# Two of four key lists moved from the product-key lookup into the tail of the causal attention ahead of it

## The chip, the cores and the metric

One Trainium2 chip, one program on its 8 cores. Four cores share a batch row, each computes the row's first stages whole and stores a quarter of its tokens at the end. The metric is the device time of the slowest core in microseconds, the median over runs.

## What is computed

The kernel chains four blocks. The change lies at the seam of the second block's attention (a1 here) and its feed-forward part (f1), a product-key memory. Cut to what matters (the layout in heads and the clamps are left out):

```python
# a1: causal attention of 16 heads of 8, keys and queries rotated, per batch row of 1024 tokens
o = softmax(causal(q @ k.T * 8 ** -0.5)) @ v
y = o @ wo + bo
# f1: per token 8 heads; batch-normed queries against 2 x 32 keys per head
sim = bn(x @ w_q) . keys                  # tokens x 16 lists of 32
top, idx = top_k(sim, 8)                  # both halves of each head
comb = top[half 0][:, None] + top[half 1][None, :]      # 64 pair sums per head
sc8, pk = top_k(comb, 8)
w = softmax(sc8)                          # 8 heads x 8 experts of 1024
out = sum(w * gelu(x @ down[expert]) * up[expert])
```

f1 reads the normed input of the block, not the output of a1. Its similarities need only statistics that are ready before a1's attention, so its lists can be made at any time after them.

## The kernel before

Each engine has its own program; they meet in semaphores (named events) and in a barrier at the end of each stage.

**The attention** (class TiledAttention, `tiled` on TensorE, ScalarE and VectorE, `attention` on SyncE, `sieve` on GpSimd). a1 has 4 items (four heads each) of 10 packs of 4 probability tiles, 40 per item, numbered 0 to 159. A first pass writes scores to a ring of two double banks (`ring_use`, L815, L826 for the mask), and VectorE takes the row maxima (L1715, L1721), 21 uses per item (0 to 20), 84 in all. The last use of an item (L807) transposes the maxima; ScalarE (`high`, L1360) and VectorE (`low`, L1741) split them in two bf16 rows, and SyncE copies these into the queries (`max_rows`, L586). The second pass makes logits from the keys (`logits`, L848) in three banks in rotation, ScalarE their exponential (L1388), GpSimd zeroes the diagonal above (L2222), TensorE weighs the values (`weigh`, L879). The ring uses of item i+1 are issued between the logits of item i by the table `sent`. The last ring use is issued with logits number 106, so VectorE is through with the maxima in the third item's last third.

**Denominators.** The sum of a step's probabilities comes out as an extra row. For steps 0 to 2 SyncE gathers it (L599), VectorE inverts (`invert`, L1749), SyncE writes it to memory (L605) and spreads it back over 128 partitions (L613), and VectorE multiplies (`even`, L694). Step 3 goes by a product (L920), Ln and Exp on ScalarE (L1411, L1413) and a multiply (L1776). The projection (`post`, L913) waits for all of them.

**Statistics for f1** are computed in a1's first 21 ring uses; the last of them, the keys scaled and turned into one 128 x 512 matrix (`scaled_keys`, L1090), stands after ring use 20 of item 0, and TensorE waits for its copy (L1521) before the first logits.

**The lookup f1** has 1024 tokens in 4 pairs of tiles. For pair j:

- `similar` (L1122, L1123) makes a tile's 512 similarities in banks 4 and 5, ScalarE copies them (`lists`, L1534).
- VectorE makes the lists: `best_keys` (32 MAX8, L1977), `key_places` (32 index searches, L1984), `best_pairs` (16 MAX8 over 64 sums, L1990; the difference to the largest, L1992; 16 index searches, L1994), `selection` (L2010 to L2052: the softmax over eight and the codes of the chosen experts). GpSimd makes the pair sums (L2243) and doubles the places (L2247). ScalarE takes the exponential (`softened`, L1554).
- TensorE turns the lists so that tokens lie along the free axis (`turn_lists`, L1132), ScalarE and VectorE split the weights in three bf16 parts (`turned`, L1546 to L1549; `middle_part` and `low_part`, L2000, L2005).
- For each half v of the pair VectorE writes one-hot codes (`one_hots`, L2068 to L2073), TensorE spreads the weights over all experts (`spread`, L1149: 64 steps x 2 x 3 matmuls of 64 rows and 8 columns), VectorE weights the hidden layer with it (`weighted`, L2081).
- `up_product` (L1159) sums over experts in 16 passes.

The hidden layer is made once by 16 `down_product` (L1116) with a gelu on ScalarE each (L1539).

The order before, on VectorE: lists of pair 0 alone; then for each j the maxima and places of pair j+1 around the split of pair j, then its `weighted` (of j-1) and `one_hots`, then the rest of the lists of j+1. On TensorE: the similarities of tiles 0 to 3 between the down products, all 16 of them first, `turn_lists(j + 1)` in the middle of spread (j, 1), and up_product(j - 2) ahead of the spreads of j.

Of the kernel before, what the change touches and what calls it, by code (L numbers as in the profile page):

```python
# [42 lines left out]
CODES = KEY_HIGH * NK  # L43
LOWEST = -3.0e38
# [24 lines left out]
class TiledAttention:  # L69
# [145 lines left out]
def build(nc, w, out):  # L215
    with ExitStack() as ctx:
# [176 lines left out]
        raw = c.f32(2 * P).rearrange("p (x n) -> p x n", x=2)  # L393
        high = c.f32(P)
        at_lists = c.at
# [4 lines left out]
        assert at_lists <= ARENA - F1_WEIGHTS  # L400
# [12 lines left out]
        chosen = c.f32(2 * 384).rearrange("p (s y n) -> p s y n", s=2, y=3)  # L413
        at = c.bf16(2 * 256).rearrange("p (s x n) -> p s x n", s=2, x=2)
        wt = c.bf16(2 * 384).rearrange("p (s x n) -> p s x n", s=2, x=3)
        rest = c.f32(128)
# [286 lines left out]
        def _(pe):  # L703
# [85 lines left out]
            def tiled(a, e, B, between=None, sums_free=None):  # L789
# [305 lines left out]
            def statistics(k):  # L1095
# [11 lines left out]
            tiled(A1, ATT["a1"], B1, statistics)  # L1107
# [4 lines left out]
            def down_product(k):  # L1112
                if k >= 2:
                    pe.wait_ge(*PK["gd"](k - 1))
                b, n = divmod(k, SB)
                pe.matmul(bank[6 + k % 2], R["f1_down"][:, b, :], xnT[:, blk(n)], start=True, stop=True).then_inc(PK["hd"].sem, 1)  # L1116


            def similar(t):
                if t >= 2:  # L1120
                    pe.wait_ge(*PK["tm"](t - 1))
                pe.matmul(bank[4 + t % 2], hT[:, t * P:(t + 1) * P], wcomb, start=True, stop=False)  # L1122
                pe.matmul(bank[4 + t % 2], ones[:, :], keyb, start=False, stop=True).then_inc(PK["sim"].sem, 1)  # L1123


            def turn_lists(j):
# [4 lines left out]
                for y in range(3):  # L1131
                    mm = pe.transpose(bank[6][:, y * P:(y + 1) * P], chosen[:, j % 2, y, :], R["ident"][:, :])  # L1132
# [3 lines left out]
            def spread(j, v):  # L1136
# [3 lines left out]
                if i >= 2:  # L1140
                    pe.wait_ge(*PK["wg"](i - 1))
                for s in range(64):
                    if v == 1 and s == 32 and j + 1 < PAIRS:
                        turn_lists(j + 1)
# [17 lines left out]

            pe.wait_ge(*PQ["kb"](1))
            similar(0)
            similar(1)
            down_product(0)
            down_product(1)
            for k in range(2, SB * KEY_LOW):
                down_product(k)
                if k == 4:  # L1170
                    similar(2)
                if k == 5:
                    similar(3)
            pe.wait_ge(*PK["gd"](SB * KEY_LOW))
            turn_lists(0)
            for j in range(PAIRS):
                if j >= 2:
                    up_product(j - 2)
                if j + 2 < PAIRS:
                    similar(2 * j + 4)  # L1180
                    similar(2 * j + 5)
                for v in range(2):
                    spread(j, v)
            up_product(PAIRS - 2)
# [82 lines left out]
        def _(act):  # L1267
# [72 lines left out]
            def tiled(a, e, B, after_values=None, after_maxima=None):  # L1340
# [182 lines left out]

            barrier(act, "a1_prep")
# [855 lines left out]
```

## Time and profile before

| | us |
|---|---|
| median of 3 runs | 1350.05 (1344.82 to 1350.81) |
| profiled execution, its own time | 1358.56 |
| span of its slowest core (the one read here) | 1356.8 |
| spans of the 8 cores | 1332.8 to 1356.8 |
| busy: TensorE / VectorE / ScalarE / GpSimd | 1019.6 / 768.1 / 601.8 / 244.8 |
| VectorE's last row maximum in a1 | 912.3 |
| a1's projection starts / f1 starts / f1's last result | 956.4 / 966.1 / 1133.8 |

Times in rows count from the first instruction of the span. A row of a timeline merges like instructions that follow each other (x is their number); what stands in brackets is the idle time before the first, and who released it. "issue" is waiting for nothing that the profile shows. The profile gives TensorE's granted clock as a share of 2.4 GHz; it has two levels, 1.2 and 2.4.

### The profile page before, as it was taken

To read this page: it belongs to the slowest core of one execution; us is meant where nothing else is said; L and a number is where in the kernel's file an instruction comes from. 1 tells how busy PE (TensorE), PEld (TensorE's weight loads), DVE (VectorE), ACT (ScalarE), POOL (GpSimd) and SP (SyncE) were. 2 spreads that over 40 slices of the span, in tenths; PEclk is the share of its full clock that TensorE was granted. 3 is DMA by queue.
4 is the path that set the end of the run, shared out by engine and by line. 5 is a ranking of instruction groups with operands and counts; after the bars stand their busy time and mean duration, and the time that the engine had idled before them with its cause. 6 is when DMAs were issued, how large, how long until landed. Compare 5 with 4: busy or idle time off the path is not lost.

```text
span 1356.8 us, 25366 instructions; the slowest of 8 cores (1332.8 to 1356.8 us)
## 1 busy us (share of the span) xinstructions
PE 1019.6 (75%) x10126; PEld 551.4 (41%) x10126; DVE 768.1 (57%) x1540; ACT 601.8 (44%) x1450; POOL 244.8 (18%) x251
## 2 busy tenths in 40 slices
PE   5649895967958996795896589997855566497996
PEld 2336562335335333533632353222334453272333
DVE  2825440674755477475555566661499961566741
ACT  3325452455555455555545304667420002433675
POOL 4000022540620054062003001224020004000001
PEclk8769897978979898897988667889875557795998
DMA  3645421150250025024040330101000004120000
GB/s 96 158 100 138 105 63 46 39 124 22 69 128 11 0 65 123 22 63 121 2 151 0 81 84 1 24 2 40 10 2 4 3 4 139 29 77 1 16 11 20
DMA packets 45017, 74.47 MB, mean 55 GB/s; under 512 B 13147, under 2 KB 17412, under 8 KB 44132
## 3 DMA queue, kind: packets, MB, share of 16 engines
q1 hardware_dynamic: 44900, 72.85, 20.6%
q8 instruction: 80, 1.31, 0.4%
q14 instruction: 37, 0.30, 0.1%
HBM read 36.04 MB, written 11.72 MB: 35 GB/s over the span
## 4 chain that ended last, share of the span: by engine, by line
PE 45%; DVE 19%; SPq 15%; DMA 8%; issue 6%; ACT 6%; POOL 0%; ACTq 0%; PEld 0%; DVEq 0%; PEldq 0%
SPq L665 10%; PE psum L879 6%; PE psum L848 5%; PE psum L815 4%; DMA arena<-dens 3%; DMA arena<-arena 2%; DVE m_part L1721 2%; PE psum L1014 2%; PE psum L761 2%; DVE arena L1872 2%; PE psum L746 2%; PE psum L826 2%; PE psum L1030 2%; PE psum L1032 2%; DVE arena L2068 2%
## 5 line engine op out<-in xcount | busy, mean ns | idle before, releaser
L1388 ACT ACTIVATE arena<-psum 128x512 f32<-128x512 f32 (+4 forms) x416 | 206.1, 547 | 145.5 <-PE psum L848 75.0
L1721 DVE TENSOR_REDUCE m_part<-psum 128x2 f32<-128x1024 f32 (+1 forms) x128 | 147.5, 1185 | 50.7 <-PE psum L815 39.3
L848 PE MATMUL psum<-arena 128*128 128x256 bf16 (+3 forms) x736 | 141.7, 291 | 35.0 <-DMA arena<-arena 21.2
L2237 POOL TENSOR_TENSOR arena<-arena 128x512 f32<-128x512 f32 x64 | 107.9, 1699 | 258.0 <-DVE arena L1872 257.5
L879 PE MATMUL psum<-arena 128*32 128x256 f32 (+3 forms) x1472 | 108.3, 408 | 9.0 <-POOL arena L2222 5.2
L848 PEld LDWEIGHTS psum<-arena 128*128 128x128 bf16 x736 | 56.7, 100 | 117.2 <-ACT arena L1388 55.3
L1329 ACT ACTIVATE arena<-psum,arena 128x128 f32<-128x128 f32 x256 | 91.0, 424 | 27.0 <-DVE arena L1687 27.0
L815 PE MATMUL psum<-arena 48*128 48x192 bf16 (+5 forms) x576 | 84.6, 338 | 18.6 <-DVE arena L1741 6.2
L1872 DVE SCALAR_TENSOR_TENSOR arena<-psum,arena 128x512 f32<-128x512 f32 x128 | 86.9, 743 | 15.9 <-ACT arena L1466 13.0
L1715 DVE TENSOR_REDUCE m_all<-psum 128x4 f32<-128x768 f32 (+1 forms) x64 | 58.2, 918 | 57.2 <-PE psum L826 57.1
L694 POOL TENSOR_TENSOR arena<-arena 128x1024 f32<-128x1024 f32 (+1 forms) x13 | 20.7, 1602 | 382.7 <-DMA arena<-dens 382.7
L729 PE MATMUL psum<-arena 64*64 64x128 f32 x1024 | 48.1, 342 | 50.2 <-DMA arena<-arena 33.2
L1149 PE MATMUL psum<-arena 64*128 64x8 bf16 x3072 | 45.2, 164 | 52.0 <-issue 30.2
L1684 DVE TENSOR_REDUCE arena<-psum 128x8 f32<-128x1024 f32 x32 | 39.1, 1223 | 61.3 <-PE psum L733 60.7
L2222 POOL TENSOR_SCALAR_AFFINE_SELECT arena<-arena 128x128 f32<-128x128 f32 x128 | 36.5, 308 | 177.4 <-ACT arena L1388 177.2
L1001 PE MATMUL psum<-hT,arena 128*128 128x512 f32 x128 | 62.2, 609 | 6.6 <-DVE hT L1820 5.0
L1329 ACT ACTIVATION_READ_ACCUMULATOR arena<-psum,arena 128x1 f32 x256 | 66.5, 264 | 0.0
L1149 PEld LDWEIGHTS psum<-arena 64*128 64x128 bf16 x3072 | 43.3, 101 | 56.7 <-issue 56.7
L729 PEld LDWEIGHTS psum<-arena 64*64 64x64 f32 x1024 | 38.4, 173 | 61.0 <-issue 30.8
L1466 ACT ACTIVATE arena<-psum 128x1024 f32<-128x1024 f32 x32 | 32.8, 1024 | 53.5 <-PE psum L1001 53.5
L879 PEld LDWEIGHTS psum<-arena 128*32 128x32 f32 x1472 | 37.8, 112 | 42.9 <-ACT arena L1388 18.9
L1854 DVE SCALAR_TENSOR_TENSOR arena<-arena 128x1024 f32<-128x1024 f32 x32 | 49.8, 1556 | 4.6 <-POOL arena L2237 4.6
(268 smaller groups left out, 1850.7 us busy)
## 6 DMA issues: line engine op xcount, KB each, us to landing
arena<-arena SPq DMA_DIRECT2D x256, 64.0 KB, 2.0
arena<-parts SPq DMA_DIRECT2D x48, 192.0 KB
arena<-arena SPq DMA_DIRECT2D x60, 128.0 KB, 2.4
arena<-dens SPq DMA_DIRECT2D x10, 512.0 KB
arena<-in_f_w SPq DMA_DIRECT2D x2, 2048.0 KB
parts<-arena SPq DMA_DIRECT2D x5, 576.0 KB, 4.6
arena<-in_f_tab SPq DMA_DIRECT2D x1, 2048.0 KB
parts<-arena SPq DMA_DIRECT2D x10, 192.0 KB, 4.2
```

Source lines behind the costliest of these rows:

```text
L665: sp.dma_start((BF.Q, BF.K)[x][row:row + 32, 2 * four + h // 2, blk(n)], staged[32 * h:32 * h + 32, i % 4, half, :]) \
L729: pe.matmul(dst[HALF * h:HALF * h + HALF, r * BL + g * P:r * BL + (g + 1) * P].rearrange("p (k x) -> p k x", k=2), BF.Q[rows, g, u * P + H ...
L815: mm = pe.matmul(dst[:, at:at + x1 - x0], B.Q[a.key_rows(h, False), slot, c, qt * P:(qt + 1) * P], keys_of(h, False, slot, c, slice(x0, x1 ...
L848: mm = pe.matmul(dst[:, at:at + q1 - q0], keys_of(r, True, slot, c, slice(kt * P, (kt + 1) * P)), B.Q[a.key_rows(r, True), slot, c, base + ...
L879: mm = pe.matmul(dst[r, q0:q1], B.V[:, b, g, kt, r], p, start=first and k == 0, stop=last and k == len(segs) - 1, skip_group_check=True)
L1001: pe.matmul(bank[2 * (i % 2) + half], R[f"f0_qk{l}"][:, 2 * x + half, four * P:(four + 1) * P], hT[:, s], start=True, stop=True).then_inc( ...
L1149: mm = pe.matmul(bank[2 * v + u][:, s * KEY_LOW:(s + 1) * KEY_LOW], onea[r, v, t, :, e], onew[r, x, v, t, :, e], start=(x == 0), stop=(x = ...
L1329: act.activation(BF.P[:, u % 4, r, g, :], score_ring[u % 2][:, r * BL + g * P:r * BL + (g + 1) * P], ACT.Exp, bias=BF.low[:, u, r, g:g + 1 ...
L1388: act.activation(B.PT[:, n % 8, 0:cols], bank[a.logit_banks[n % len(a.logit_banks)]][:, 0:cols], ACT.Exp, scale=a.scale) \
L1721: dve.tensor_reduce(row[:, h0:h1 + 1:h1 - h0], score_ring[r % 2].rearrange("p (r x) -> p r x", r=2)[:, :, 0:x1 - x0], AX_X, ALU.max).then_ ...
L1872: dve.scalar_tensor_tensor(out=into, in0=bank[2 * (i % 2) + half], scalar=V[:, 2 * x + half:2 * x + half + 1], in1=table, op0=ALU.mult, op ...
L2237: pool.tensor_tensor(by_cos[:, i % 2, half], by_cos[:, i % 2, half], by_sin[:, i % 2, half], op).then_inc(e["sum"].sem, 1)
```

## The change

The list work of VectorE is cut into 12 parts per pair. All parts of pairs 0 and 1 are issued behind the last maximum of a1, with the three steps of the denominators in fixed places between them. Their four similarities are issued on TensorE behind logits 109, 111, 113 and 115, into free halves of the score ring; the copies on ScalarE behind the next probability each, and the exponential of the differences behind probabilities 128 and 152 (114 + 2m for part 7 and part 19). GpSimd makes the pair sums ahead of its sieve of 118 and 142, the doubled places ahead of 126 and 150. The scaled keys move to ring use 18 of item 0. In f1 the turn of pair j+1 moves behind spread (j, 1), the up product of j-1 or the last eight down products between the two spreads, and `weighted(j)` follows in the same round. The lists of pairs 2 and 3 stay in f1, between the one-hots and the weightings. `spread` itself keeps its 384 matmuls of 64 rows.

```diff
+PARTS, AHEAD_PARTS = 12, 24
+def list_times(a):
+    at = a.order[len(a.items) - 1, a.ring - 1]
+    start = {use: n for n, uses in a.sent.items() for use in uses}[a.uses[at]]
+    similar = {start + 3 + 2 * t: t for t in range(4)}
+    first = start + 8
+    return similar, [first + 2 * m for m in range(AHEAD_PARTS)]
...
 # TensorE
                         for use in a.sent.get(i * a.total + n, ()):
                             ring_use(*use)
+                        if i * a.total + n in similar_at:
+                            beside(similar_at[i * a.total + n])
...
+                elif k == A1.ring - 3:
+                    scaled_keys()
                 elif k == A1.ring:
-                    scaled_keys()
                     pe.wait_ge(*PQ["wcs"](1))
...
+            def first_similar(t):
+                r = A1.order[len(A1.items) - 1, A1.ring - 1]
+                dst = 2 * ((r + 1) % 2) + t if t < 2 else 2 * (r % 2) + t - 2
+                pe.wait_ge(*ATT["a1"]["maxed"](r if t < 2 else r + 1))
+                similar(t, bank[dst])
...
-                    if v == 1 and s == 32 and j + 1 < PAIRS:
-                        turn_lists(j + 1)
...
+            turn_lists(0)
+            late_similar(4)
+            late_similar(5)
+            for k in range(KEY_LOW):
+                down_product(k)
+            late_similar(6)
+            late_similar(7)
             for j in range(PAIRS):
...
+                spread(j, 0)
+                if j == 0:
+                    for k in range(KEY_LOW, SB * KEY_LOW):
+                        down_product(k)
+                else:
+                    up_product(j - 1)
+                spread(j, 1)
+                if j + 1 < PAIRS:
+                    turn_lists(j + 1)
             up_product(PAIRS - 1)
...
 # ScalarE, in the loop over probabilities
+                            if n - 1 in similar_at:
+                                first_lists(similar_at[n - 1])
+                            if n in soft:
+                                softened(soft[n])
...
+            def opening():
+                statistics()
+                combined_keys()
...
+            tiled(A1, ATT["a1"], B1, opening, None, first_lists, softened)
...
 # VectorE
+            def lists_part(m):
+                j, part = divmod(m, PARTS)
+                if part < 2:
+                    best_keys(j, 16 * part)
+                elif part < 6:
+                    key_places(j, 8 * (part - 2))
+                elif part == 6:
+                    best_pairs(j)
+                elif part < 9:
+                    pair_places(j, 8 * (part - 7))
+                elif part == 9:
+                    inverse_sum(j)
+                    first_marks(j)
+                elif part == 10:
+                    marked_keys(j)
+                else:
+                    chosen_codes(j)
+
+            def tail_parts():
+                a, e, B = A1, ATT["a1"], B1
+                for m in range(AHEAD_PARTS):
+                    lists_part(m)
+                    if m == 1:
+                        even(dve, a, B, 0)
+                    if m == 3:
+                        inverted(a, B, 1)
+                    if m == 7:
+                        even(dve, a, B, 1)
+                    if m == 8:
+                        inverted(a, B, 2)
+                    if m == 13:
+                        even(dve, a, B, 2)
...
             for j in range(PAIRS):
...
                 middle_part(j)
                 low_part(j)
...
+                one_hots(j, 0)
+                if j + 1 < PAIRS:
+                    late_parts(j + 1, 0, 4)
+                one_hots(j, 1)
+                if j + 1 < PAIRS:
+                    late_parts(j + 1, 4, 9)
+                weighted(j, 0)
+                if j + 1 < PAIRS:
+                    late_parts(j + 1, 9, PARTS)
+                weighted(j, 1)
...
 # GpSimd, in the sieve
+                            if n in sums:
+                                pair_sums(sums[n])
+                            if n in doubled:
+                                doubled_places(doubled[n])
```

The buffers `raw`, `high`, `at`, `wt` and `rest` move in memory, and `chosen` gets four places instead of two; `best_pairs` loses its index searches to `pair_places`, `selection` is cut into `inverse_sum`, `first_marks`, `marked_keys` and `chosen_codes`, with the same instructions.

## Rows read from the trace of the kernel before

**Rows 1.** Busy time by stretch: last maximum to end of a1, then f1.

```profile
core 5: us, PE busy (x) PEld busy (x) DVE busy (x) ACT busy (x) POOL busy (x), PEclk, DMA share, GB/s
912.30:966.10 53.80, 42.24 (x230) 13.28 (x230) 6.40 (x9) 30.56 (x64) 14.55 (x48) 0.90 0.10 32
966.10:1133.80 167.70, 101.01 (x3212) 73.99 (x3212) 136.95 (x704) 25.37 (x48) 14.87 (x8) 0.65 0.01 3
```

**Rows 2.** Chain that ended last, denominators and projection: start, us, what.

```profile
920.13 8.83 DMA arena<-dens
...
930.71 3.77 DMA dens<-arena
...
954.43 1.23 DVE arena L694
...
956.40 8.91 PE psum L913 x16
```

**Rows 3.** The same chain in f1, the lists on VectorE.

```profile
970.55 3.06 DVE arena L1977 x32
973.61 5.16 DVE arena L1984 x32
...
981.12 3.13 DVE arena L1994 x17
...
990.77 2.97 DVE arena L1977 x32
...
1045.72 2.04 DVE arena L1990 x16
...
1080.12 2.05 DVE arena L1990 x16
```

**Rows 4.** Timeline of VectorE in f1: one-hots of a half, then a weighting.

```profile
1095.81 4.42 DVE L2068 TENSOR_TENSOR arena<-w_iota_kk,arena 128x8192 bf16<-128x8192 bf16 x1
...
1101.61 1.22 DVE L2081 TENSOR_TENSOR arena<-psum,arena 128x1024 f32<-128x1024 f32 x1
```

**Rows 5.** Timeline of TensorE in f1: spreads (L1149), a turn, up products.

```profile
1038.89 2.12 PE L1149 MATMUL psum<-arena 64*128 64x8 bf16 x146 [5.93 <-DVE arena L2073]
1042.87 1.87 PE L1149 MATMUL psum<-arena 64*128 64x8 bf16 x128 [1.85 <-issue]
...
1092.20 0.90 PE L1132 MATMUL psum<-w_ident,arena 128*128 128x128 f32 x3 [3.40 <-DVE arena L2052]
...
1097.40 6.66 PE L1159 MATMUL psum<-arena 128*128 128x256 f32 x16
1103.99 3.10 PE L1149 MATMUL psum<-arena 64*128 64x8 bf16 x233
...
1123.56 5.53 PE L1159 MATMUL psum<-arena 128*128 128x256 f32 x16
```

**Rows 6.** Timelines around the first logits of a1 and of the last attention.

```profile
804.92 5.47 DVE L1721 TENSOR_REDUCE m_part<-psum 128x2 f32<-128x768 f32 x5
...
811.50 0.28 DVE L1741 SCALAR_TENSOR_TENSOR arena<-psum,arena 32x128 bf16<-32x128 f32 x1 [0.85 <-ACT arena L1360]
...
810.95 6.87 PE L1090 MATMUL psum<-arena 128*128 128x32 f32 x32
818.51 0.61 PE L848 MATMUL psum<-arena 128*128 128x512 bf16 x1 [0.69 <-ACT arena L1521]
...
1229.50 0.28 DVE L1741 SCALAR_TENSOR_TENSOR arena<-psum,arena 16x128 bf16<-16x128 f32 x1 [4.85 <-ACT arena L1360]
...
1233.26 0.59 PE L848 MATMUL psum<-arena 128*128 128x256 bf16 x2 [5.79 <-issue]
```

**Rows 7.** Timeline of TensorE in f1, down products at the full clock.

```profile
985.58 5.61 PE L1116 MATMUL psum<-xnT,arena 128*128 128x512 f32 x12 [2.41 <-ACT arena L1539]
```

**Rows 8.** Timeline of ScalarE in a1's last item, probabilities 127 to 154.

```profile
928.19 1.43 ACT L1388 ACTIVATE arena<-psum 128x512 f32<-128x512 f32 x4 [0.42 <-PE psum L848]
931.85 2.49 ACT L1388 ACTIVATE arena<-psum 128x256 f32<-128x256 f32 x5 [2.23 <-PE psum L848]
...
943.60 2.07 ACT L1388 ACTIVATE arena<-psum 128x512 f32<-128x512 f32 x4 [0.33 <-PE psum L848]
```

More of the change, by code:

```diff
@@ L392, in build @@
         onew = c.bf16(3 * 2 * 64 * KEY_LOW).rearrange("p (x v t k e) -> p x v t k e", x=3, v=2, t=32, k=KEY_LOW)
[L393 to L395 removed]
+        at = c.bf16(2 * 256).rearrange("p (s x n) -> p s x n", s=2, x=2)
+        wt = c.bf16(2 * 384).rearrange("p (s x n) -> p s x n", s=2, x=3)
+        rest = c.f32(128)
+        assert c.at <= ARENA - F1_WEIGHTS
         c = Carver()
@@ L786, in value_rows, with tiled @@
                     mm.then_inc(e["vmm"].sem, 1)
-            def tiled(a, e, B, between=None, sums_free=None):
+            def tiled(a, e, B, between=None, sums_free=None, beside=None):
+                similar_at = list_times(a)[0] if beside else {}
                 per_step = len(a.items) // a.steps
@@ L1337, in windowed, with tiled @@
                 take(QT - 1)
-            def tiled(a, e, B, after_values=None, after_maxima=None):
+            def tiled(a, e, B, after_values=None, after_maxima=None, first_lists=None, softened=None):
+                similar_at, parts_at = list_times(a) if first_lists else ({}, ())
+                soft = {parts_at[j * PARTS + 7]: j for j in range(PAIRS) if j * PARTS + 7 < len(parts_at)}
                 for b in range(a.batches):
@@ L1695, in windowed, with inverted, tiled @@
                 moved(QT - 1)
-            def tiled(a, e, B, between=None):
+            def inverted(a, B, s):
+                po = POST[a.name]
+                dve.wait_ge(*po["den"](16 * a.halves * (s + 1)))
+                if s >= 1:
+                    dve.wait_ge(*po["out_den"](16 * a.halves * s))
+                dve.reciprocal(B.inv, B.den).then_inc(po["inv"].sem, 1)
+                if a.halves == 2:
+                    dve.wait_ge(*po["inv"](2 * s + 1))
+                    dve.tensor_scalar(B.inv[64:P, :], B.inv[64:P, :], small[64:P, 7:8], None, ALU.mult).then_inc(po["inv"].sem, 1)
+            def tiled(a, e, B, between=None, tail=None):
                 n = a.tall * a.heads
@@ L1761, in tiled @@
                     if (i, k) in a.invert_at:
-                        invert(a.invert_at[i, k])
+                        inverted(a, B, a.invert_at[i, k])
                     if (i, k) in a.even_at:
                         even(dve, a, B, a.even_at[i, k])
-                for s in range(a.steps - 1):
+                if tail:
+                    tail()
+                for s in range(0 if tail else a.steps - 1):
                     if s >= len(a.invert_at):
-                        invert(s)
+                        inverted(a, B, s)
                     if a.sieve and s >= len(a.even_at):
@@ L2210, in values, with pair_sums, doubled_places @@
                 pool.memset(B.V.rearrange("p b g t (j n) -> p (b g t j) n", j=4)[:, :, 8:9], 1.0).then_inc(e["zeroed"].sem, 1)
+            def pair_sums(j):
+                pool.wait_ge(*PK["top"](32 * j + 32))
+                pool.tensor_tensor(comb.rearrange("p g (a b) -> p g a b", a=TOPK),
+                                   top[:, :, 0, :].unsqueeze(3).broadcast_to((P, 16, TOPK, TOPK)),
+                                   top[:, :, 1, :].unsqueeze(2).broadcast_to((P, 16, TOPK, TOPK)), ALU.add).then_inc(PK["comb"].sem, 1)
+            def doubled_places(j):
+                pool.wait_ge(*PK["idx"](32 * j + 32))
+                pool.tensor_copy(twice.rearrange("p (n e) -> p n e", e=2),
+                                 idx.rearrange("p g x r -> p (g x r)").unsqueeze(2).broadcast_to((P, 256, 2))).then_inc(PK["twice"].sem, 1)
             def sieve(a, e, B):
+                at = list_times(a)[1]
+                sums = {at[j * PARTS + 2]: j for j in range(PAIRS) if j * PARTS + 2 < len(at)}
+                doubled = {at[j * PARTS + 6]: j for j in range(PAIRS) if j * PARTS + 6 < len(at)}
                 for i, (s, qbs) in enumerate(a.items):
```

184 lines of the change are left out of this document (70 added, 114 removed).

## The prediction

> **What bounds the kernel now.** I read the busy time by stretch first [rows 1], then the chain that ended last through the end of the causal attention and the key lookup behind it [rows 2, 3], then single engines over the same time [rows 4 to 8]. In the 53.8 us from the last row maximum to the end of the attention VectorE works 6.4 us, TensorE 42.2, ScalarE 30.6. In the 167.7 us of the lookup VectorE works 137.0, and TensorE 101.0 at a mean clock of 0.65 [rows 1]. So the change moves work from a stage where VectorE is full into one where it idles. The question is what else holds that idle time and what then bounds the lookup.
>
> The tail has two nearly equal chains. One is the denominators: three times a transfer of 1.8 to 3.8 us out to memory, one of 7.6 to 8.9 us spreading it back, then one multiply of 1.2 us and one reciprocal (about 0.5) on VectorE; the last ends at 955.7 [rows 2]. The other is TensorE and ScalarE on the probabilities, to about 951. The projection starts at 956.4 behind both [rows 2].
>
> In the lookup one pair's list parts take 20.2 us of VectorE (970.55 to 990.77: 3.1 maxima, 5.2 places, 2.3 pair maxima, 9.7 pair places and selection) [rows 3]; a half's one-hots take 5.8 and its weighting 1.15 [rows 4]. A pair period is 34.4 us (1045.72 to 1080.12) [rows 3], and 20.2 + 2 x 5.8 + 2 x 1.15 = 34.1 fills it: the stage is VectorE's.
>
> TensorE's spread of a half is 384 matmuls. They come in bursts of 128 at 1.87 us with 1.85 us of "issue" before the next [rows 5]: that is instruction supply, not data. Two spreads in a row took 19.6 us (1103.99 to 1123.56), 9.8 each. A spread after a pause has 146 to 233 matmuls at hand: from 1038.89 on, 146 + 128 + 110 end near 1048.2, 9.3 us, and with 233 at hand about 7 [rows 5]. I take 9.0, bounds 7 and 9.8.
>
> **Part 1, the scaled keys three uses earlier.** The 32 passes took 6.87 us after the last maximum, and item 0's first logits began at 818.51 behind the copy of their result [rows 6]. Now they stand between uses 17 and 18 of the score ring. VectorE took five maxima (uses 15 to 19) of 1.09 us from 804.92; TensorE may write use 17 after maximum 15, so it is through with it at about 806.5 and returns with the next scores at 814.0, where VectorE could have gone on at 808.2: the last maximum and the low part (811.50) come 5.8 us later, the latter at 817.3. The first logits then wait for the transfer of the max rows: in the last attention logits began 3.8 us after its low part [rows 6]. 817.3 + 3.8 = 821.1 against 818.5: **+2.6 us**. Bounds: if the products hid wholly, 811.5 + 3.8 = 815.3, or -3.2; if the rows' transfer takes 2 us longer, +4.6.
>
> **Part 2, four similarities in the attention's tail.** Six fp32 products of 512 columns took 5.61 us [rows 7], 0.9 each. A similarity is two such, 1.8 us; four are 7.2 us on TensorE, behind logits 109, 111, 113 and 115. ScalarE's four copies (0.6 each) fit in what TensorE then leaves it. TensorE lost about 0.3 us to ScalarE per four logits before, and the banks of logits in hand absorb some: I take 5.0 us of delay on the rest of the probabilities (bounds 3 and 7).
>
> **Part 3, VectorE's 24 parts and three reciprocal-and-multiply steps in one line.** Times are those of before. The second copy is done at 921.2. Maxima of pair 0: 924.2. Then the first multiply, which waits for the spread that still lands at 929.0 [rows 2]: 4.8 us idle, done 930.2. Places (half): 932.8; reciprocal 1: 933.3, against 930.7 before. Out 2.8, back 8.7: 944.8. Places 935.9, pair maxima and difference 938.3, half the pair places 939.8, then the second multiply waits 5.0, done 946.0. Pair places 947.6, reciprocal 2 948.1, out and back 958.7. Selection 954.6, maxima of pair 1 957.7, the third multiply waits 1.0, done 959.9. Places 965.1, pair maxima and difference 967.5, the rest of pair 1 at 977.1.
>
> ScalarE now takes the exponential of these differences inside its stream of probabilities, behind numbers 128 and 152; it is in order, so all later probabilities queue behind the wait, TensorE's logits (three banks deep) behind them. Numbers 127 to 130 ran from 928.19, so 128 ended near 929.0 before [rows 8], and 934.0 now; the difference comes at 938.3. Of the 4.6 us lost, some 2.1 come back, as ScalarE idled 2.2 us before number 131 anyway [rows 8]: delay 7.5. Numbers 151 to 154 ran from 943.60, so 152 ended near 944.6, now 952.1; its difference comes at 967.5. The delay becomes 23.2 and, with logits in hand, 22.7 at the end. GpSimd's sieve waits behind the pair sums and the doubled places, but ends at 966.9, inside this stall. The denominator product starts near 974, its inverse is ready near 978.3, just behind VectorE's 977.1, the projection at 979.2 instead of 956.4: **+22.8 us**. Bounds: VectorE's work alone without a wait (921.2 + 2 x 20.2 + three multiplies and two reciprocals, 4.7) ends at 966.3, +12; if the TensorE clock has fallen in the pause and stays at half through the projection (16 passes of 0.9 instead of the 8.91 us of [rows 2]), 5 more, +28.
>
> **Part 4, the lookup without those parts.** Both pairs' lists are gone from its front (40.4 us of VectorE), as is the early exponential. From its start at 0: turn, two similarities, eight down products (paced by a table load and ScalarE's gelu), two similarities and a copy, 16.5; VectorE has the one-hots by 8.3, so TensorE sets this. Spread 9.0; eight down products 9.9 (0.9 each at the full clock, twice that for the first 5 us, an estimate); spread 9.0: 44.4. Turn to first one-hot is 2.5 us (1092.20 to 1095.81 less the weighting) [rows 4, 5], one-hots 5.8: next spread at 52.7. Between the spreads of a pair now stands an up product instead of in the gap: nothing of TensorE's covers these 8.3 us, and the turn moved behind the second spread. For pairs 1 and 2 VectorE has 5.7 + 5.8 + 8.0 + 1.15 + 6.5 = 27.2 from one first one-hot to the turn, TensorE 9.0 + 6.6 + 9.0 = 24.6 [rows 4, 5]; VectorE decides, 27.2 + 8.4 = 35.6 twice: 123.9. Pair 3: 24.6, weighting 1.2, up product 5.5, copy 0.4: 155.6, against 167.7. **-12.1 us**. Bounds: spreads at 9.8 and down products at half clock throughout, -4.4; no supply gaps at all (384 at 14.6 ns, 5.6 us), four spreads on the path save 13.6 more, -25.7. The moved buffers and the split of functions issue nothing new: nothing.
>
> The Trainium skill ("Runtime: NRT & Kernel Launch", Instruction fetch mechanics) says the sequencer fetches the next 16 KiB block while it executes the current one and that crossing a block is mostly hidden. By that, part 4 would be near -25.7; the 1.85 us gaps of [rows 5] at every 128 matmuls with their weight loads speak against it here.
>
> **Sum.** 2.6 + 22.8 - 12.1 = +13.3. The profiled execution took 1358.56 us (span 1356.8), 8.5 over the median of 1350.05; I add the difference to the median: **1363.4**.
>
> **Rivals.** *A, a softer tail*: the spread-backs land beside the lists and only the work counts. Tail +12, sum +2.5, 1352.6. For it: one transfer out took 3.8 where two took 1.8. Against: the first spread lands at 929.0 whatever VectorE does. *B, faster*: TensorE is no longer starved in the lookup, as it gets each spread behind a slow product. Place: four spreads of pairs 0 and 3. Price: -13.6, and, since it then works without pauses, the down products and the up products of pair 3 run at the full clock, another -7.5 (3.0, 2.7, 1.8); sum -7.8, 1342.3. The sign turns, given that clock, at a spread of 7.5 us. Against: the gaps in all spreads of [rows 5]. *C, a dearer tail and lookup*: the clock falls in the stall and stays at half, spreads take 9.8: 5 and 7.7 us more, sum +26.0, 1376. For it: the clock of 0.65 in the lookup [rows 1].
>
> **How the numbers follow.** Forecast 0.62 (own range 1355 to 1371), A 0.15, B 0.10, C 0.13. 0.5% is 6.75 us, about what a measurement of this kernel can tell from no change. Above 1356.8 lie C and the forecast but for a flank of 0.02: slower 0.73. A, that flank and a weak B (0.02): same 0.19. The rest of B: faster 0.08. The range reaches down through A and leaves out B and half of C, some 0.17: 1350 to 1374.
>
> **What would show it.** Right: ScalarE idle for some 15 us behind probability 152 waiting on VectorE's subtraction, and 4 us behind 128; VectorE idle about 5 us each at the first two multiplies; projection 22 to 28 us later; the lookup 150 to 160 us long with periods near 35.6; item 0's logits 2 to 3 us later behind the rows' transfer. Wrong: no ScalarE stall in the last item, or a lookup under 145 us, or spreads without gaps.

## The result and the profile after

The changed kernel took 1358.04 us (median of 5 runs, 1355.50 to 1361.91) against 1349.01 (5 runs): ratio 1.0062, 95% interval 1.0033 to 1.0090, or +8.4 us (+4.5 to +12.1). It is slower, by a little more than the 0.5% bound of the prediction, which said 1363.4; the interval reaches below that bound. A second comparison later gave 1365.90 against 1347.93, ratio 1.0121 (1.0086 to 1.0157), or +16.3 us. Medians and ratios, here and below, leave out the executions in which one group of four cores (0 to 3 or 4 to 7) ran longer than the other at a lower granted clock, or that took over 1.5% more than the fastest. The profiled execution of the changed kernel took 1355.5 us, span 1353.8.

The first view is the busy time by stretch of the changed kernel, over the same two stretches as [rows 1]: from the last row maximum to the end of a1 with its projection, then f1 to its last result.

```profile
core 6: us, PE busy (x) PEld busy (x) DVE busy (x) ACT busy (x) POOL busy (x), PEclk, DMA share, GB/s
902.55:978.38 75.83, 51.14 (x246) 16.24 (x246) 47.63 (x333) 33.60 (x70) 20.85 (x52) 0.80 0.07 23
978.38:1133.70 155.32, 93.28 (x3196) 70.54 (x3196) 97.36 (x380) 19.87 (x40) 5.12 (x4) 0.66 0.01 3
```

Beside [rows 1], VectorE now works 47.6 us in the first stretch instead of 6.4, and 97.4 instead of 137.0 in the lookup. The 40 us did move. TensorE works 51.1 us in the first stretch instead of 42.2, four similarities among it, and the stretch is 75.8 us long instead of 53.8; the lookup is 155.3 instead of 167.7.

The chain that ended last through the tail (start, us, what), beside [rows 2]:

```profile
908.39 1.75 DMA dens<-arena
910.15 8.43 DMA arena<-dens
918.60 1.56 DVE arena L704
...
923.23 2.96 DMA dens<-arena
926.21 7.89 DMA arena<-dens
934.12 1.23 DVE arena L704
...
939.14 8.37 DMA arena<-dens
947.53 2.27 DVE arena L704
949.81 5.17 DVE arena L2013 x32
...
955.03 0.61 POOL arena L2298
955.64 0.50 POOL arena L2318 x2
...
956.28 1.94 PE psum L890 x8
...
966.03 2.09 PE psum L933 x2
...
969.44 0.70 DVE arena L1810
...
970.28 5.15 PE psum L926 x11
```

Before, list work was nowhere in this chain; only transfers and short steps were. Now 2.6 us of places (L2013, 17 of 32 searches) stand between the first multiply and the second transfer out, and all 32 places of pair 1 stand behind the third multiply, with the pair's doubled places (L2298), the sieve (L2318) and the last probabilities after them. GpSimd works in order too: the sieve of 150 stands behind the doubled places, and TensorE's weighing of the values waits for that sieve.

```profile
956.28 1.94 PE L890 MATMUL psum<-arena 128*32 128x512 f32 x8 [13.70 <-POOL arena L2318]
```

The timeline of ScalarE in the tail (in brackets the idle time and who released it), beside [rows 8]:

```profile
927.06 0.87 ACT L1411 ACTIVATE arena<-psum 128x512 f32<-128x512 f32 x2 [1.15 <-PE psum L859]
928.20 0.31 ACT L1563 ACTIVATE arena<-arena 128x128 f32<-128x128 f32 x1 [0.26 <-DVE arena L2021]
...
941.54 1.09 ACT L1411 ACTIVATE arena<-psum 128x512 f32<-128x512 f32 x2 [0.33 <-PE psum L859]
957.35 0.31 ACT L1563 ACTIVATE arena<-arena 128x128 f32<-128x128 f32 x1 [14.73 <-DVE arena L2021]
```

The 14.73 us behind probability 152 is the stall: ScalarE waits for VectorE's subtraction of pair 1, with 7 probabilities still to make. Its exponential begins at 957.35, TensorE's weighing behind the sieve at 956.28, so two engines are held by VectorE's list steps at nearly the same time, and the chain runs through GpSimd. Behind 128 ScalarE's wait is only 0.26.

The timeline of VectorE around the three multiplies:

```profile
918.60 1.56 DVE L704 TENSOR_TENSOR arena<-arena 128x1024 f32<-128x1024 f32 x1 [4.17 <-DMA arena<-dens]
...
934.12 1.23 DVE L704 TENSOR_TENSOR arena<-arena 128x1024 f32<-128x1024 f32 x1 [4.39 <-DMA arena<-dens]
...
947.53 2.27 DVE L704 TENSOR_TENSOR arena<-arena 128x1024 f32<-128x1024 f32 x1 [0.84 <-DMA arena<-dens]
```

The three waits for the denominators are the ones predicted. The same chain in the lookup, beside [rows 3]:

```profile
1035.47 4.32 DVE arena L2148
...
1070.81 4.32 DVE arena L2148
```

The same one-hot comes every 35.34 us, where the list step of [rows 3] came every 34.4: two of the four list steps are gone from the lookup, and the rounds that are left are no shorter.

**Stages.** One number per stage makes the kernels comparable. The stages are: *opening*, from the first covariance product of the statistics to the first logits; *items*, to the last low part (120 probabilities); *tail*, to the projection's first pass; *projection*, to its last copy; *lookup*, to its last result; *rest*, to the end of the span. Each is the mean over the eight cores of the profiled execution, in us. "Long" counts the cores that took over 96 us for the items (the others took 85 to 88). The sum is against the mean of the two rows of before, without the items; the last column is the measured ratio, taken of 1350 us.

| kernel | opening | items | long | tail | projection | lookup | rest | sum | measured |
|---|---|---|---|---|---|---|---|---|---|
| before | 40.4 | 92.1 | 4 | 39.6 | 7.9 | 169.3 | 221.8 | | |
| before, again | 39.7 | 87.3 | 0 | 39.4 | 7.8 | 169.9 | 221.1 | | -0.3 |
| changed | 42.9 | 86.9 | 0 | 62.8 | 7.4 | 157.2 | 218.6 | +10.5 | +8.4 |
| changed, again | 43.3 | 89.5 | 2 | 63.9 | 7.5 | 157.1 | 219.2 | +12.6 | +16.3 |
| waits unhooked | 43.2 | 89.5 | 2 | 60.8 | 9.8 | 156.2 | 220.1 | +11.7 | +22.1 |
| unhooked, again | 43.3 | 89.4 | 2 | 60.9 | 9.8 | 156.4 | 219.1 | +11.1 | +12.0 |
| keys back | 40.5 | 92.0 | 4 | 63.5 | 7.6 | 157.4 | 219.1 | +9.7 | +9.7 |
| one pair ahead | 43.0 | 86.9 | 0 | 47.0 | 7.2 | 156.9 | 219.6 | -4.8 | -6.9 |
| and keys back | 39.8 | 87.0 | 0 | 46.7 | 7.1 | 156.9 | 219.9 | -8.1 | -11.1 |
| and waits later | 39.7 | 87.1 | 0 | 45.7 | 7.3 | 157.1 | 218.8 | -9.9 | -12.2 |
| changed, short spreads | 43.0 | 86.9 | 0 | 63.7 | 7.5 | 125.5 | 220.3 | -18.5 | |
| before, short spreads | 39.7 | 87.2 | 0 | 39.2 | 7.8 | 157.4 | 220.2 | -14.2 | |

### The profile page after: what moved, and what is told of

Read it like the earlier page. It is cut to its first block, busy times and chain, and to the rows that moved or that the text cites. A ratio compares the mean times of both kernels' runs of the same rounds, so it can differ in the third digit from the quotient of the medians.

```text
span 1353.8 us, 25356 instructions; the slowest of 8 cores (1337.7 to 1353.8 us)
## 1 busy us (share of the span) xinstructions
PE 1004.8 (74%) x10126; PEld 546.4 (40%) x10126; DVE 768.4 (57%) x1540; ACT 597.9 (44%) x1448; POOL 241.3 (18%) x251
## 4 chain that ended last, share of the span: by engine, by line
PE 46%; DVE 19%; SPq 12%; ACT 7%; DMA 7%; issue 7%; POOL 1%; ACTq 0%; PEld 0%; DVEq 0%; PEldq 0%
SPq L675 8%; PE psum L890 6%; PE psum L859 5%; PE psum L826 4%; DVE m_part L1762 3%; DVE arena L1906 3%; DMA arena<-dens 2%; DMA arena<-arena 2%; PE psum L1027 2%; PE psum L771 2%; PE psum L756 2%; PE psum L1174 2%; PE psum L1043 2%; PE psum L1051 2%; PE psum L1045 2%
## 5 line engine op out<-in xcount | busy, mean ns | idle before, releaser
L859 PE MATMUL psum<-arena 128*128 128x256 bf16 (+3 forms) x736 | 138.3, 286 | 32.9 <-DMA arena<-arena 21.7
L890 PE MATMUL psum<-arena 128*32 128x256 f32 (+3 forms) x1472 | 105.1, 398 | 24.8 <-POOL arena L2318 21.2
L826 PE MATMUL psum<-arena 48*128 48x192 bf16 (+5 forms) x576 | 81.2, 325 | 21.3 <-DMA arena<-parts 6.6
L1906 DVE SCALAR_TENSOR_TENSOR arena<-psum,arena 128x512 f32<-128x512 f32 x128 | 87.0, 744 | 17.1 <-ACT arena L1493 14.2
L704 POOL TENSOR_TENSOR arena<-arena 128x1024 f32<-128x1024 f32 (+1 forms) x13 | 20.8, 1606 | 375.9 <-DMA arena<-dens 375.9
L1174 PE MATMUL psum<-arena 64*128 64x8 bf16 x3072 | 44.3, 164 | 51.9 <-issue 51.1
L1714 DVE TENSOR_REDUCE arena<-psum 128x8 f32<-128x1024 f32 x32 | 39.2, 1224 | 66.3 <-PE psum L743 65.8
L2318 POOL TENSOR_SCALAR_AFFINE_SELECT arena<-arena 128x128 f32<-128x128 f32 x128 | 37.9, 320 | 168.7 <-ACT arena L1411 168.6
L739 PEld LDWEIGHTS psum<-arena 64*64 64x64 f32 x1024 | 37.3, 168 | 67.0 <-issue 37.2
L890 PEld LDWEIGHTS psum<-arena 128*32 128x32 f32 x1472 | 37.6, 111 | 57.7 <-issue 32.5
```

What stands on the lines that cost most here:

```text
L739: pe.matmul(dst[HALF * h:HALF * h + HALF, r * BL + g * P:r * BL + (g + 1) * P].rearrange("p (k x) -> p k x", k=2), BF.Q[rows, g, u * P + H ...
L826: mm = pe.matmul(dst[:, at:at + x1 - x0], B.Q[a.key_rows(h, False), slot, c, qt * P:(qt + 1) * P], keys_of(h, False, slot, c, slice(x0, x1 ...
L859: mm = pe.matmul(dst[:, at:at + q1 - q0], keys_of(r, True, slot, c, slice(kt * P, (kt + 1) * P)), B.Q[a.key_rows(r, True), slot, c, base + ...
L890: mm = pe.matmul(dst[r, q0:q1], B.V[:, b, g, kt, r], p, start=first and k == 0, stop=last and k == len(segs) - 1, skip_group_check=True)
L1174: mm = pe.matmul(bank[2 * v + u][:, s * KEY_LOW:(s + 1) * KEY_LOW], onea[r, v, t, :, e], onew[r, x, v, t, :, e], start=(x == 0), stop=(x = ...
L1906: dve.scalar_tensor_tensor(out=into, in0=bank[2 * (i % 2) + half], scalar=V[:, 2 * x + half:2 * x + half + 1], in1=table, op0=ALU.mult, op ...
```

## The experiments

**1. The kernel before, unchanged.** It tells what a single profiled execution draws.

> The kernel before, run as a kernel of its own, to see each core's span and granted clock in five executions. The stages of the changed kernel gave +2.5 us in the opening, +22.5 in the tail and -11.9 in the lookup (means over cores), +13.1 together, and yet the medians differ by 8.4 to 9. Theory 1 (clock): in the profiled execution of before four cores of eight ran the items of the causal attention at a granted clock of 0.81 and took 97.3 us from first logits to last maximum instead of 86 to 88; in the changed one none did. If that is a matter of the execution, other executions of before have cores at mean clocks of 0.83 beside cores at 0.85 in changing numbers, and its profile shows the split again or not, on other cores. Ratio to before 1.000 within 0.3%. Theory 2: something in the changed kernel really shortens the items; then before always shows about four cores at 97 us and the changed kernel none.

Measured: ratio 0.9998 (0.9962 to 1.0034). Opening, tail, projection, lookup and rest repeated within 0.7 us; only the items differed, 87.3 against 92.1, as no core was long this time. So the items' 5 us between the first profiles of before and changed is no effect of the change.

**2. The waits taken out of the engines in order.** ScalarE's exponential of pair 1 goes behind all probabilities, GpSimd's pair sums and doubled places of pair 1 behind its whole sieve:

```diff
-                soft = {parts_at[j * PARTS + 7]: j for j in range(PAIRS) if j * PARTS + 7 < len(parts_at)}
+                soft = {parts_at[7]: 0} if first_lists else {}
...
+                if first_lists:
+                    softened(1)
...
-                sums = {at[j * PARTS + 2]: j for j in range(PAIRS) if j * PARTS + 2 < len(at)}
-                doubled = {at[j * PARTS + 6]: j for j in range(PAIRS) if j * PARTS + 6 < len(at)}
+                sums = {at[2]: 0}
+                doubled = {at[6]: 0}
```

> The changed kernel, but the exponential of pair 1 stands behind all probabilities of a1 on ScalarE, and GpSimd makes pair 1's sums and doubled places behind its whole sieve. So no probability, sieve or weighing waits for the lists of pair 1. Theory (VectorE's own line of 24 parts and three multiplies sets the tail): the 14.7 us stall of ScalarE goes, the probabilities end 13 us or more earlier, but the projection starts only 1 to 4 us earlier than in the changed kernel, as VectorE's line ends at about 967 there against the 969.4 of the last multiply; time 0 to -4 us against the changed kernel, +4 to +9 against before. Rival (the wait in ScalarE's and GpSimd's order is the cause): the tail shortens by 10 us or more.

The timeline of ScalarE in this kernel, then the end of its chain:

```profile
958.69 0.60 ACT L1393 ACTIVATE arena<-psum 128x512 f32<-128x512 f32 x1 [1.20 <-PE psum L890]
968.38 0.31 ACT L1565 ACTIVATE arena<-arena 128x128 f32<-128x128 f32 x1 [9.09 <-DVE arena L2023]
```

```profile
958.24 2.60 DVE arena L704
960.84 5.15 DVE arena L2015 x32
965.99 2.04 DVE arena L2021 x16
968.05 0.29 DVE arena L2023
968.34 3.12 DVE arena L2028 x17
...
977.99 0.62 DVE arena L1812
978.61 0.14 issue
978.74 6.53 PE psum L926 x8
```

Here the probabilities are through at 959.3 and nothing of them waits, yet the projection starts at 978.74, straight behind VectorE's last list step (977.50) and the multiply by the last denominators (L1812). The tail is 60.9 us in both profiles against 62.8 and 63.9 with the waits. So the stall of ScalarE is a symptom: VectorE's one line of work sets the tail, and the waits (those of ScalarE and of GpSimd, taken out together) put 2 to 3 us on top. Those come back in the projection: behind a TensorE pause of 17.42 us its 16 passes took 9.97 us at a granted clock of 0.71, against 7.30 at 0.97 in the changed kernel.

```profile
978.74 9.97 PE L926 MATMUL psum<-arena 128*128 128x512 f32 x16 [17.42 <-DVE arena L1812]
```

The measured time missed: 1369.89, ratio 1.0164 (1.0113 to 1.0215), +22 us where the stages add up to +11.7. Experiment 9 returns to it.

**3. The scaled keys back behind use 20**, the rest as changed:

```diff
-                elif k == A1.ring - 3:
-                    scaled_keys()
                 elif k == A1.ring:
+                    scaled_keys()
...
-            tiled(A1, ATT["a1"], B1, opening, None, first_lists, softened)
+            tiled(A1, ATT["a1"], B1, statistics, combined_keys, first_lists, softened)
```

> The changed kernel with the scaled keys back behind ring use 20 of item 0. Theory: the opening from first covariance product to first logits goes back from 42.8 us to about 40.4 (mean of cores), -2.4 us on the whole time, so +6 against before. Rival (the products hide and the loss is noise): the opening keeps 42 to 43 us or gets longer, time unchanged or up.

Measured: opening 40.5 instead of 42.9, so this part of the change costs 2.4 us, in its stage. The time, 1360.58, ratio 1.0072 (1.0042 to 1.0101), where +6 us against before were expected and +9.7 came, isn't measurably below the changed kernel's: 2.4 us is 0.2%, less than the interval resolves.

**4. Only pair 0's lists ahead.** If VectorE's line sets the tail, half the lists must leave most of it free. Tiles 6 and 7 get a similarity buffer of their own (`sim3`), as the lists of pair 1 are now made later:

```diff
-PARTS, AHEAD_PARTS = 12, 24
+PARTS, AHEAD_PARTS = 12, 12
...
-                    if m == 13:
+                    if m == 11:
                         even(dve, a, B, 2)
```

> The changed kernel with only pair 0's 12 parts in the tail; pair 1's go into the lookup between the one-hots and weightings of pair 0, the third multiply of the denominators behind part 11, and pair 3's similarities get a buffer of their own. Theory (VectorE sets the tail through its line, TensorE sets the lookup's first pair period): VectorE's line ends with the third spread-back as before, only the four similarities and the first wait for pair 0's difference delay the probabilities, tail +7 us against before instead of +22.5; the lookup stays at 155 to 159 us, since pair 1's 20 us of lists fit into a period of TensorE. Sum 2.5 + 7 - 11 = -1.5, 1344 to 1351, same as before or a little faster. Rival (the list work is worth as much in the lookup as in the tail): the lookup gets 12 us or more longer, time as the changed kernel.

Measured: 1345.93, ratio 0.9949 (0.9913 to 0.9985), some 7 us below before. Experiment 9 shows that a single comparison can shift by 8 to 10 us; the stages, which repeat better, add up to -4.8. The tail is 47.0 us, +7.5 over before instead of +23.9, and the lookup is 156.9, no longer than with both pairs ahead. The second pair's lists bring nothing in the lookup: the first pair's round there is as long as TensorE needs for two spreads and the down products between them, and VectorE has room for one pair's lists beside it. In this kernel's profile the second spread of that round ends at 1020.51 and VectorE's last list step at 1020.55, and the turn follows at 1020.60.

**5. The same with the scaled keys back**, the edits of 3 and 4 together.

> Only pair 0 ahead, and the scaled keys back behind ring use 20. Theory: opening 40.4 instead of 42.8 us, all else as with one pair ahead: 2.4 us less than that kernel, which took 0.9949 of before, so 0.993. Rival: the opening's loss is made good elsewhere, and both are equal.

Measured: 1345.60, ratio 0.9918 (0.9887 to 0.9949); opening 39.8, tail 46.7, lookup 156.9. The opening and the tail came as expected.

**6. And the waits later**: pair sums ahead of the sieve of 120 instead of 118, doubled places ahead of 132 instead of 126, the exponential behind 134 instead of 128.

```diff
+                soft = {parts_at[10]: 0} if first_lists else {}
...
+                sums = {at[3]: 0}
+                doubled = {at[9]: 0}
```

> As the kernel with one pair ahead and the keys back, and besides the three hooks of pair 0 stand later: the pair sums before the sieve of 120 instead of 118, the doubled places before 132 instead of 126, the exponential behind 134 instead of 128. Theory (of the 7.5 us by which the tail is longer with one pair ahead, the four similarities' products are 5 and the waits for pair 0's lists the rest): tail from last maximum to projection 43.5 to 45 us instead of 47, ScalarE has no wait for the subtraction; 2 to 3 us less than the kernel with the keys back. Rival (the third spread-back ends the tail): it stays at 47, as VectorE's line is not touched.

Measured: 1342.70, ratio 0.9910 (0.9881 to 0.9939), some 12 us below before (-9.9 by stages). The tail is 45.7, 1.0 us shorter than in experiment 5 where 2 to 3 were expected: the expectation counted idle ScalarE time only. The chain now passes through GpSimd's sieve (timelines of GpSimd and VectorE in this kernel):

```profile
938.75 6.79 POOL L2318 TENSOR_SCALAR_AFFINE_SELECT arena<-arena 128x128 f32<-128x128 f32 x14 [0.19 <-ACT arena L1411]
```

```profile
939.10 1.17 DVE L2044 TENSOR_TENSOR arena<-w_iota_ri,arena 128x2048 bf16<-128x2048 bf16 x1
...
940.49 1.30 DVE L2057 TENSOR_TENSOR arena<-arena 128x2048 bf16<-128x2048 bf16 x1
```

14 sieves took 6.79 us, 0.49 each with the gaps (0.29 each when alone), while VectorE ran its two-input operations on the chosen codes.

**7. Short spreads in the changed kernel.** Each half gets one of its three matmuls per step, 128 instead of 384; the middle and low parts of the weights are left out of the sum:

```diff
-                        for x in range(3):
+                        for x in range(1):
```

> The changed kernel with only the high part of the weights spread: 128 matmuls per half instead of 384; middle and low parts are left out of the product. Theory (in the changed kernel TensorE's spreads are on the path in pairs 0 and 3 and VectorE decides pairs 1 and 2): the spread of a half takes 2 to 3.5 us instead of 9, the lookup goes from 157 to 131 to 136 us, the period of pairs 1 and 2 stays at 35.4. Rival (TensorE bounds all of it): 8 x 6 = 48 us, the lookup at 110. Other rival (VectorE alone): it stays above 150.

Measured: 1332.09 us in a single execution; lookup 125.5, 31.7 us less, 5 us beyond the shortest expected. The chain of this kernel:

```profile
1001.33 1.76 PE psum L1174 x128
...
1025.63 4.32 DVE arena L2148
...
1060.97 4.32 DVE arena L2148
```

The period of the middle pairs stays 35.34 us with a third of the spread: VectorE alone sets it. What was saved lies outside them, in the rounds of pairs 0 and 3, where the prediction placed it. On core 6, the one that both profiles show, the lookup went from 155.3 to 124.8 us. The two spreads of pair 0 went from 8.7 and 8.5 us to 1.8 and 1.7, those of pair 3 from 11.3 and 8.3 to 3.8 and 1.7: 27.9 us together, 7.0 a spread. So the 256 matmuls left out cost 27 ns each with their gaps, where a burst with its instructions at hand runs at 14.6. Another 2.3 us came off the eight down products between the spreads of pair 0: 16 passes took 7.4 us at a granted clock of 1.00, against 9.6 at 0.75 in the changed kernel, where the spread with its gaps goes before them.

**8. The same cut in the kernel before** (left out alike).

> The kernel before with the same cut. Theory (VectorE bounds the lookup of before): the periods stay at 34.4 us and only the two spreads behind VectorE's last one-hots are saved, 10 to 13 us: lookup 157 to 160 instead of 169. Rival (the spreads bound the periods): 25 us or more.

Measured: 1334.27 in a single execution; lookup 157.4 instead of 169.6, period 34.4 unchanged. Before, only 12 us of the lookup hung on the spreads.

**9. The changed kernel and the unhooked one again, on one chip.**

> The changed kernel as it is, on the chip of the next kernel. My sum by stages (opening +2.5, tail +23.2, lookup -12.1 us, the later stages -2) says +11 to +13 us over the kernel before, ratio 1.008 to 1.010, if both draw the lower clock equally often; the first comparison gave 1.0062 with 1.0033 to 1.009. Clock theory: in its profiled execution a core that shows a granted clock of 0.81 between its first logits and the last low part takes 96 to 98 us for that stretch, one at 1.00 takes 85 to 88; tail 62 to 64, lookup 156 to 158 on either. Rival, the later stages give the time back: then the ratio stays near 1.006 and the last result to the end of the span is 3 us or more shorter than 221 in this profile too.

> The kernel of r2_unhook once more, unchanged, beside the changed kernel on the same chip. It measured 1.0164 where its stages add up to no more than the changed kernel's. Clock theory: that measurement drew more cores at the lower clock (3.0 of 8 per run against 1.6); with five rounds it comes to 1.006 to 1.012, within 0.5% of r9_after_again, with a tail of 60 to 62 us and 9 to 10 us from the projection's start to its last copy. Rival, the order itself costs: it stays at 1.014 or more, 0.5% or more above r9_after_again.

Measured: changed 1365.90, ratio 1.0121 (1.0086 to 1.0157), above the 1.008 to 1.010 expected; unhooked 1359.47, ratio 1.0089 (1.0049 to 1.0129), as expected. The stages repeated within 1.1 us apart from the items. The ratios had swapped their order: what each kernel measures by itself shifts by 8 to 10 us between two comparisons, more than either interval tells. Experiment 2's +22 is therefore no price of its order. The view by core of the changed kernel, and the stretch 840 to 880 us inside the items, of core 1 and of core 2:

```profile
core 0: 1350.3 us, clock 0.845
core 1: 1344.8 us, clock 0.851
core 2: 1363.1 us, clock 0.832
core 3: 1364.9 us, clock 0.839
```

```profile
840.00:880.00 40.00, 38.38 (x305) 12.70 (x303) 30.69 (x31) 28.58 (x60) 14.07 (x52) 1.00 0.11 22
```

```profile
840.00:880.00 40.00, 37.90 (x252) 10.91 (x257) 27.90 (x29) 24.30 (x50) 8.85 (x32) 0.81 0.12 21
```

Core 1 is granted the full clock and its ScalarE does 60 instructions; core 2 is granted 0.81 and does 50. Cores 2 and 3 took 96.0 and 97.2 us for the items, and they are the two longest spans; the time is that of the slowest core, so one such core can move it by up to about 10 us. The mean granted clock over the eight cores and the runs compared was 0.846 in the first comparison of the changed kernel and 0.842 in the second; for the unhooked one 0.842 and then 0.848. Each time the lower one has the higher ratio. That is an association over four sets of runs, not an experiment on the clock.

## Why the prediction came out as it did

**Right.** The direction, what bounds each stage, and the three terms. Over the two profiles of each kernel, the opening cost +3.1 (predicted +2.6), the tail +23.9 (+22.8), the lookup -12.5 (-12.1). In the opening the mechanism is the one forecast: VectorE idles 6.27 us before its last two maxima of item 0 (5.8 predicted), and the first logits wait for the transfer of the max rows, no longer for the scaled keys:

```profile
818.48 0.59 PE L859 MATMUL psum<-arena 128*128 128x512 bf16 x1 [4.22 <-DMA arena<-arena]
```

In the tail the milestones on VectorE hold within 0.6 us; one stall on the way did not come where it was put (below). All times count from the end of the first multiply (930.2 in the prediction, 920.16 in the profile):

| | predicted | measured |
|---|---|---|
| second multiply done | +15.8 | +15.2 |
| third multiply done | +29.7 | +29.6 |
| ScalarE through with probability 152 | +21.9 | +22.5 |
| VectorE's difference of pair 1 | +37.3 | +37.2 |
| VectorE through with the lists | +46.9 | +46.9 |
| projection | +49.0 | +50.1 |

In the lookup the period of pairs 1 and 2 was to be 35.6 and is 35.34, set by VectorE (experiment 7); turn to next spread 8.3, measured 8.46 (1021.55 to 1030.01); the supply gaps stayed, as this stretch of TensorE's timeline shows beside [rows 5]:

```profile
1013.04 2.06 PE L1174 MATMUL psum<-arena 64*128 64x8 bf16 x151
1016.57 1.78 PE L1174 MATMUL psum<-arena 64*128 64x8 bf16 x128 [1.47 <-issue]
1020.02 1.60 PE L1174 MATMUL psum<-arena 64*128 64x8 bf16 x105 [1.67 <-issue]
1021.55 0.90 PE L1157 MATMUL psum<-w_ident,arena 128*128 128x128 f32 x3
```

**Where steps missed.**
- *The stall of 4.6 us behind probability 128* was 0.26. ScalarE was through with 128 at +7.8 instead of +3.8, because a delay of much the same size had come earlier: it idled 4.37 us up to 921.85, for the weighing of values (L890), which itself had waited 3.65 us for the sieve. GpSimd was held by its pair sums (1.95 us) and by two sieves that took 1.53 together instead of 0.5. The prediction priced GpSimd's queue only behind 152, not behind 118. That the term came out right all the same is in part luck: the two delays have different causes and happen to be equally long. What saved the end of it is that ScalarE had to wait for VectorE's difference in either case.
- *The last link of the tail*: +50.1 instead of +49.0. The prediction had the denominators' inverse ready 1.2 us behind VectorE's lists; the lists end at 967.09, and the inverse is multiplied at 969.44, 2.35 later. In between the sieve of the last probabilities (L2318 at 962.90) took 1.21 us instead of 0.3. The prediction also let only ScalarE hold the last probabilities; the chain runs through GpSimd's doubled places and sieve, at nearly the same time.
- *The spreads, 9.0 us each.* On core 6 the four that lie on the path took 8.7, 8.5 (pair 0), 11.3 and 8.3 (pair 3), 36.8 together against 36.0: the sum is right, the sizes are not, and 11.3 (105 matmuls at hand, so three gaps) lies outside the stated bounds of 7 and 9.8. Behind an up product they took 6.8 (1044.35 to 1051.12, pair 1), 8.8 and 8.3 us. The first had 258 matmuls at hand, so that one more burst ended it; the others had 237 and 216 and needed a third burst with its gap. The prediction's "about 7" with 233 at hand leaves that gap out: in the kernel before, the spread of [rows 5] that begins so at 1103.99 took 8.4 us. For pair 1 it cost and brought nothing, as VectorE sets that pair's time.
- *The rest of the kernel*, taken as untouched, is 2.6 us shorter (221.5 to 218.9, seen in both profiles; 218.8 to 220.3 in all the other edited kernels). Part of it can come without the change: the kernel before with short spreads (experiment 8) has the old code there and took 220.2. The cause was not tried and stays open.
- *The sum against the median*: 1363.4 was worked out, 1358.04 and 1365.90 were measured. The three terms measure +14.5 instead of +13.3; with the projection (-0.4) and the rest (-2.6) the stages add up to +11.5, between +8.4 and +16.3. That the forecast lies between the two measurements says little, as they are 8 us apart. The prediction treated the profiled execution's 8.5 us over the median as a constant; four cores of that profile were long in the items, which is a matter of the single execution.

**The rivals.** A (softer tail, only the work counts) fell: VectorE waited 4.17, 4.39 and 0.84 us in its line, and the tail is +24. B (no starved spreads) fell: 8.3 to 11.3 us for the four spreads on the path, against the 7.5 at which its sign turned. Its second half, that TensorE's clock rises once the spreads have no gaps, shows in experiment 7. C (dearer) fell in the lookup, but for one spread of 11.3. Its other half, a projection at a lower clock behind a long pause, is real but appeared only in experiment 2, where the pause was 17.42 us (granted clock 0.71), and cost 2.7 us, not 5. In the changed kernel the projection, at 0.97, was even quicker than before (7.3 us against 8.9 at 0.80).

The rule of the Trainium skill ("Runtime: NRT & Kernel Launch", Instruction fetch mechanics), that fetching beyond a block is mostly hidden, doesn't hold for these streams: the gaps are there in both kernels, and experiment 7 puts the price of 256 matmuls with their weight loads at 7.0 us a spread, 27 ns each instead of 14.6.

**Where the gain went.** The change takes 12.5 us out of the lookup and pays 23.9 for it in the tail, because VectorE's work moved under chains that need VectorE in between. One pair ahead gains the same in the lookup and pays 7.5 (experiment 4); with the keys where they were and the waits later it is 0.9% faster than before (experiment 6).

## What to carry to other kernels

Idle time of an engine isn't free room when short steps of another chain must pass through it: lay out the receiving engine's line with its waits, and stop adding where that line becomes longer than the chain beside it (here after one pair, not two). Ask also what the emptied stage does with the second half of what is taken out; its first round was TensorE's already with the first half gone. And with eight cores whose clock varies from run to run, compare stages core by core: sums of stages repeated within about 2 us where whole times differed by 8 to 10.

## What the runs showed of the hardware

- VectorE and GpSimd hold each other up. A multiply (L704) of 1.23 us took 1.56 and 2.27 beside GpSimd's pair sums, and two sieves right behind them took 1.53 together instead of 0.5:

```profile
917.14 1.95 POOL L2291 TENSOR_TENSOR arena<-arena 128x1024 f32<-128x1024 f32 x1
919.03 1.53 POOL L2318 TENSOR_SCALAR_AFFINE_SELECT arena<-arena 128x128 f32<-128x128 f32 x2
...
946.78 1.94 POOL L2291 TENSOR_TENSOR arena<-arena 128x1024 f32<-128x1024 f32 x1 [16.25 <-DVE arena L2006]
```

  The maxima (MAX8, one input) were not stretched so: 32 took 3.07 us at 911.37, as in [rows 3]. The Trainium skill ("SBUF — State Buffer", Who interferes with whom) says that a VectorE instruction with two SBUF inputs contends with a GpSimd instruction that reads SBUF, and calls the pair of ports that they share an exclusive lock. The traces agree: the multiplies end 1.07 and 1.08 us after the pair sums that began before them (pair sums to 919.09 and 948.72, multiplies to 920.16 and 949.80), close to the 1.23 us that one takes alone, as if they had started only then. In experiments 2 and 6 the same multiply took 2.60 and 2.74 us, and ended 1.08 and 1.07 us after its pair sums.
- TensorE's granted clock differs from core to core in one execution: 0.81 and 1.00 in the same stretch of the same program, 96 to 97 us against 85 to 88 for 120 probabilities. Which cores it was changed from run to run.
